# Attention scores from two 64-partition row tiles into two PSUM banks, with one maximum and one difference over both

## What was changed

The wq and wk columns, their biases and the rotation tables are put into another order of heads on the host, so that of each group of four heads two belong to each row half (partitions 0 to 63, 64 to 127). `kbd` has two blocks per group in place of four, at half the size; each 64-partition half has its own pair of blocks. A score product has K = 64 and 96 columns, and there are twelve per slot in place of six of 192 columns; the upper and lower row half write to different banks, six heads each. The mask is put in by four products of 288 columns with K = 64, in place of six of 192 with K = 128. The maximum and the difference are one instruction each over both banks (2 x 6 heads) in place of two each. ScalarE's copies of k keep their number and shape.

```diff
--- before.py
+++ after.py
@@ -71,10 +71,11 @@
     ang = (np.arange(S, dtype=np.float32)[:, None] * inv[None, :]).astype(np.float32)
     cos, sin = np.cos(ang), np.sin(ang)
     rope = np.zeros((P, TPG, 2, half), np.float32)
+    pairs = np.concatenate([head_at(c) * (HD // 2) + np.arange(HD // 2) for c in range(HEADS)])
     for t in range(TPG):
         place = (t * P + np.arange(P)) % S
-        rope[:, t, 0] = cos[place]
-        rope[:, t, 1] = sin[place]
+        rope[:, t, 0] = cos[place][:, pairs]
+        rope[:, t, 1] = sin[place][:, pairs]
     c["rope"] = rope.reshape(P, -1)
     mask = np.zeros((P, S), np.float32)
     causal = np.where(np.tril(np.ones((S, S), bool)), 0.0, -1.0e30).astype(np.float32)
@@ -99,6 +100,11 @@
 SMALL = SPARE0 + SPP
 
 
+def head_at(place):
+    g, r, j = place // 4, place // 2 % 2, place % 2
+    return r * (HEADS // 2) + 2 * g + j
+
+
 def slot_of_first_transposes(T):
     return 4 * (T // TPG - 1) + T % TPG
 
@@ -162,7 +168,7 @@
         identb_sb = sb("identb_sb", [P, P], BF16)
         rope_sb = sb("rope_sb", [P, TPG, 2, D // 2])
         mask_sb = sb("mask_sb", [P, S])
-        maskb_sb = sb("maskb_sb", [P, 4, S], BF16)
+        maskb_sb = sb("maskb_sb", [P, HEADS // 2, S], BF16)
         small_sb = sb("small_sb", [P, SMALL])
         orderf_sb = sb("orderf_sb", [P, P])
         order_sb = sb("order_sb", [P, P], BF16)
@@ -193,7 +199,7 @@
         qk = sb("qk", [P, 2, HEADS, 32])
 
         qT = sb("qT", [P, HG, GT + NPATCH])
-        kbd = sb("kbd", [P, HG, 4, GT])
+        kbd = sb("kbd", [P, HG, 2, GT])
         vbd = sb("vbd", [P, 2, 2, HEADS // 2, 2, HD + 1])
 
         sm = sb("sm", [P, HEADS * S])
@@ -260,7 +266,9 @@
         tok = sb("tok", [CR, E, CC], U32)
 
 
-        bank = [ctx.enter_context(nc.psum_tensor(f"bank{i}", [P, 512], F32)) for i in range(8)]
+        scores_ps = ctx.enter_context(nc.psum_tensor("banks01", [P, 2, 512], F32))
+        bank = [scores_ps[:, 0, :], scores_ps[:, 1, :]]
+        bank += [ctx.enter_context(nc.psum_tensor(f"bank{i}", [P, 512], F32)) for i in range(2, 8)]
         v_ps = bank[5][:, 0:D]
         xt0_ps, xt1_ps = bank[5][:, D:D + P], bank[5][0:D1, D + P:D + 2 * P]
         ow = HEADS * (HD + 1)
@@ -489,15 +497,19 @@
                 pe.wait_ge(s_qkT, 5 * (tile_of_slot(i) + 1))
                 if i >= 1:
                     pe.wait_ge(s_pT, 2 * i)
+                for r in range(2):
+                    half = slice(r * HALF, (r + 1) * HALF)
+                    for lo in (0, HALF):
+                        pe.matmul(bank[r][lo:lo + HALF, 0:HEADS // 2 * S], identb_sb[half, half],
+                                  maskb_sb[half, :, :].rearrange("p a b -> p (a b)"), start=True, stop=False)
                 for g in range(HG):
-                    o = bank[g // 2][:, (g % 2) * 4 * S:(g % 2 + 1) * 4 * S]
-                    for lo in (0, HALF):
-                        pe.matmul(o[lo:lo + HALF, :], identb_sb[:, lo:lo + HALF],
-                                  maskb_sb[:, :, :].rearrange("p a b -> p (a b)"), start=True, stop=False)
                     for two in range(2):
                         lo, at = two * HALF, (2 * (i % 4) + two) * S
-                        mm = pe.matmul(o[lo:lo + HALF, :].rearrange("p (j k) -> p j k", k=S),
-                                       qT[:, g, at:at + HALF], kbd[:, g, :, at:at + S], start=False, stop=True)
+                        for r in range(2):
+                            half = slice(r * HALF, (r + 1) * HALF)
+                            o = bank[r][lo:lo + HALF, g * 2 * S:(g + 1) * 2 * S]
+                            mm = pe.matmul(o.rearrange("p (j k) -> p j k", k=S), qT[half, g, at:at + HALF],
+                                           kbd[half, g, :, at:at + S], start=False, stop=(g == HG - 1))
                 mm.then_inc(s_sc, 1)
 
             def turn_probs(i):
@@ -745,7 +757,7 @@
                 if g >= 1:
                     act.wait_ge(s_sc, 4 * (g - 1) + 2 + t)
                 for j in js:
-                    act.copy(kbd[32 * j:32 * j + 32, :, j, t * P:(t + 1) * P],
+                    act.copy(kbd[32 * j:32 * j + 32, :, j % 2, t * P:(t + 1) * P],
                              bank[3][32 * j:32 * j + 32, 0:HG * P].rearrange("p (g k) -> p g k", g=HG)).then_inc(s_qkT, 1)
 
             def copy_q(T):
@@ -941,17 +953,12 @@
                 dve.wait_ge(s_sc, i + 1)
                 if i >= 1:
                     dve.wait_ge(s_exp, i)
-                sc8 = bank[0][:, 0:8 * S].rearrange("p (h k) -> p h k", k=S)
-                sc4 = bank[1][:, 0:4 * S].rearrange("p (h k) -> p h k", k=S)
-                sm3 = sm[:, :].rearrange("p (h k) -> p h k", k=S)
-                dve.tensor_reduce(mx[:, 0:8], sc8, AX.X, ALU.max).then_inc(s_mx, 1)
-                dve.tensor_reduce(mx[:, 8:12], sc4, AX.X, ALU.max).then_inc(s_mx, 1)
-                dve.wait_ge(s_mx, 2 * i + 1)
-                dve.tensor_tensor(sm3[:, 0:8, :], sc8, mx[:, 0:8].unsqueeze(2).to_broadcast([P, 8, S]),
-                                  ALU.subtract)
-                dve.wait_ge(s_mx, 2 * i + 2)
-                dve.tensor_tensor(sm3[:, 8:12, :], sc4, mx[:, 8:12].unsqueeze(2).to_broadcast([P, 4, S]),
-                                  ALU.subtract).then_inc(s_sh, 1)
+                sc = scores_ps[:, :, 0:HEADS // 2 * S].rearrange("p r (h k) -> p r h k", k=S)
+                mx2 = mx[:, :].rearrange("p (r h) -> p r h", r=2)
+                dve.tensor_reduce(mx2, sc, AX.X, ALU.max).then_inc(s_mx, 1)
+                dve.wait_ge(s_mx, i + 1)
+                dve.tensor_tensor(sm[:, :].rearrange("p (r h k) -> p r h k", r=2, k=S), sc,
+                                  mx2.unsqueeze(3).to_broadcast([P, 2, HEADS // 2, S]), ALU.subtract).then_inc(s_sh, 1)
 
             def attention(i):
                 dve.wait_ge(s_pv, i + 1)
@@ -1043,7 +1050,7 @@
             dve.wait_ge(s_ident, 16)
             dve.wait_ge(s_mask, 16)
             dve.tensor_copy(identb_sb[:, :], ident_sb[:, :])
-            dve.tensor_copy(maskb_sb[:, :, :], mask_sb[:, :].unsqueeze(1).to_broadcast([P, 4, S])).then_inc(s_maskb, 1)
+            dve.tensor_copy(maskb_sb[:, :, :], mask_sb[:, :].unsqueeze(1).to_broadcast([P, HEADS // 2, S])).then_inc(s_maskb, 1)
             norm1(0)
             statistics1(1)
             norm1(1)
@@ -1284,6 +1291,7 @@
     g = IMG // PATCH
     a = {k: np.asarray(v) for k, v in locals().copy().items() if isinstance(v, np.ndarray) or hasattr(v, "dtype")}
     flat = a["x"].reshape(B, g, PATCH, g, PATCH, CH).transpose(2, 4, 5, 0, 1, 3).reshape(PK, P, B * NPATCH)
+    by_place = np.concatenate([head_at(c) * HD + np.arange(HD) for c in range(HEADS)])
     by_parity = np.arange(D).reshape(HEADS // 2, 2, HD).transpose(1, 0, 2).reshape(-1)
     arrays = {
         "patches": flat.transpose(1, 0, 2),
@@ -1292,8 +1300,8 @@
         "tokb": np.tile(a["L0_tok_b"][None, :], (P, 1)),
         "tokw": a["L0_tok_W"].reshape(PK, P, D).transpose(1, 0, 2),
         "wqkv": np.concatenate([
-            np.concatenate([a["L0_attn_Wq"], a["L0_attn_Wk"], a["L0_attn_Wv"][:, by_parity]], axis=1),
-            np.concatenate([a["L0_attn_bq"], a["L0_attn_bk"], a["L0_attn_bv"][by_parity]])[None, :]], axis=0),
+            np.concatenate([a["L0_attn_Wq"][:, by_place], a["L0_attn_Wk"][:, by_place], a["L0_attn_Wv"][:, by_parity]], axis=1),
+            np.concatenate([a["L0_attn_bq"][by_place], a["L0_attn_bk"][by_place], a["L0_attn_bv"][by_parity]])[None, :]], axis=0),
         "wo": np.concatenate([a["L0_attn_Wo"], a["L0_attn_bo"][None, :]], axis=0),
         "gate": a["L0_ffn_gate_w"].T,
         "w13": a["L0_ffn_w13"].transpose(0, 2, 1).reshape(E * D, 2 * H),
```

## What the kernel has to compute

```python
q = rope(X @ Wq + bq); k = rope(X @ Wk + bk); v = X @ Wv + bv     # X: (32, 48, 192), 12 heads of 16
scores = jnp.einsum('bqhd,bkhd->bhqk', qh, kh) / jnp.sqrt(jnp.float32(hd))
scores = jnp.where(causal[None, None, :, :], scores, -jnp.inf)
weights = jax.nn.softmax(scores, axis=-1)
out = jnp.einsum('bhqk,bkhd->bqhd', weights, vh).reshape(B, S, D)
return out @ Wo + bo
```

## The kernel as it stood

| what | value |
|---|---|
| median of 3 runs | 317.95 us (317.9 to 319.46) |
| profiled execution: own time, span | 319.48 us, 317.6 us |
| TensorE busy | 268.7 us (85%) |
| VectorE busy | 170.9 us (54%) |
| ScalarE busy | 132.5 us (42%) |
| chain that ended last: scores product (L499) | 5% |

### Its profile

The page is one execution under the profiler, slowest core; times in us unless marked ns, Lnnn a source line. Parts: engine busy times, 40 slices in busy tenths (PEclk is TensorE's granted clock), DMA queues, the critical chain, the costliest instruction groups (busy, mean ns, idle before and its releaser), DMA issues.

```text
span 317.6 us, 6022 instructions
## 1 busy us (share of the span) xinstructions
PE 268.7 (85%) x2094; PEld 216.9 (68%) x2096; DVE 170.9 (54%) x531; ACT 132.5 (42%) x326; POOL 118.2 (37%) x140
## 2 busy tenths in 40 slices
PE   7768957999999999988733999999999999999900
PEld 3438735677768877766520479898989899989900
DVE  4552335457778767657773246465564647382200
ACT  1004146367566746673321163545363535443120
POOL 6012132122234543472686000816162535434370
PEclk9967989899999999999987799999999999999985
DMA  7290039801000210020112804657565575741231
GB/s 235 54 253 7 10 75 386 237 3 39 2 1 2 80 41 0 29 78 15 50 32 71 244 23 134 134 147 141 161 119 184 94 191 91 209 66 16 30 28 18
DMA packets 24542, 29.64 MB, mean 93 GB/s; under 512 B 3553, under 2 KB 21507, under 8 KB 24387
## 3 DMA queue, kind: packets, MB, share of 16 engines
q1 hardware_dynamic: 17955, 20.52, 23.3%
q0 software_dynamic: 5904, 8.48, 13.2%
q10 hardware_dynamic: 656, 0.30, 0.4%
HBM read 18.87 MB, written 10.08 MB: 91 GB/s over the span
## 4 chain that ended last, share of the span: by engine, by line
PE 63%; DVE 9%; issue 7%; DMA 7%; ACT 5%; POOL 5%; SPq 0%; DVEq 0%; ACTq 0%; POOLq 0%
PE bank L700 13%; PE bank L499 5%; DMA zs<-slots 4%; PE bank L438 3%; PE bank L469 3%; PE bank L524 3%; PE bank L460 3%; PE bank L684 3%; PE bank L685 3%; PE bank L677 3%; PE bank L678 3%; PE bank L681 3%; PE bank L461 3%; POOL slots L1216 2%; PE bank L484 2%
## 5 line engine op out<-in xcount | busy, mean ns | idle before, releaser
L1267 POOL DMA_INDIRECT out_rows<-yw,tok x32 | 51.7, 1614 | 85.2 <-ACT yw L866 77.9
L700 PE MATMUL bank<-w_sb,zero_sb 128*120 128x192 f32 x256 | 43.4, 328 | 1.0 <-DVE zero_sb L1141 0.5
L700 PEld LDWEIGHTS bank<-w_sb,zero_sb 128*120 128x120 f32 x256 | 41.4, 183 | 2.0 <-issue 1.9
L1141 DVE TENSOR_TENSOR zero_sb<-zero_sb,bank 128x480 f32<-128x480 f32 x32 | 20.9, 653 | 33.3 <-ACT zero_sb L857 33.3
L1191 POOL TENSOR_TENSOR qk<-rc,rs 128x192 f32<-128x192 f32 x24 | 13.7, 590 | 53.7 <-DVE rs L938 53.7
L857 ACT ACTIVATE zero_sb<-bank 128x480 f32<-128x480 f32 x32 | 18.3, 572 | 31.8 <-PE bank L685 31.8
L866 ACT ACTIVATE yw<-zero_sb,zs 120x192 f32<-120x192 f32 x32 | 12.8, 448 | 35.8 <-DVE zero_sb L1153 35.8
L1216 POOL DMA_INDIRECT slots<-rows,slot x24 | 24.7, 1028 | 7.2 <-issue 6.9
L428 PE MATMUL bank<-idle_sb 128*128 128x512 bf16 x55 | 18.4, 489 | 9.1 <-DMA slots<-rows,slot 4.4
L677 PE MATMUL bank<-z0h,wah 128*128 128x480 f32 x64 | 25.3, 395 | 0.4 <-ACT z0h L842 0.4
L684 PE MATMUL bank<-z,wbh 128*128 128x480 f32 x64 | 24.4, 381 | 0.3 <-DVE z L1133 0.3
(11 more groups left out here) (142 smaller groups left out, 585.5 us busy)
## 6 DMA issues: line engine op xcount, KB each, us to landing
rawa_sb<-in_w SPq DMA_DIRECT2D x8, 512.0 KB, 3.8
rawb_sb<-in_w SPq DMA_DIRECT2D x16, 256.0 KB, 4.8
w_sb<-in_w SPq DMA_DIRECT2D x8, 384.0 KB, 3.6
slots<-zero_sb POOLq DMA_DIRECT2D x1, 3030.0 KB, 11.9
zs<-slots SPq DMA_DIRECT2D x8, 378.8 KB, 4.6
patch_sb<-in_patches SPq DMA_DIRECT2D x1, 1152.0 KB, 6.8
out_rows<-h_all SPq DMA_DIRECT2D x4, 288.0 KB
tokw_sb<-in_tokw SPq DMA_DIRECT2D x1, 576.0 KB, 4.0
```

The source lines that it names most:

```text
L700: mm = pe.matmul(bank[6 + c // 2][0:CR, (c % 2) * D:(c % 2 + 1) * D], hT[:, m, c * CR:(c + 1) * CR], w2_sb[:, par, m, :], start=(m == 0), ...
L1267: pool.indirect_dma_start(out=out, out_offset=bass.IndirectOffsetOnAxis(ap=tok[:, e, c:c + 1], axis=0), in_=yw[:, c, :], in_offset=None, b ...
```

## Measured

| | kernel before | changed kernel |
|---|---|---|
| median | 318.36 us (315.76 to 319.85, 10 runs) | 310.8 us (307.48 to 315.32, 10 runs) |
| profiled execution: span, mean granted clock | 317.6 us, 0.941 | 308.8 us, 0.933 |
| TensorE, VectorE, ScalarE busy | 268.7, 170.9, 132.5 us | 259.5, 168.2, 132.6 us |

The medians are 7.6 us apart, 2.4%, against 3.8 us or 1.2% forecast. The ratio of 0.97 (95% interval 0.9651 to 0.9749) is that of the quicker executions: it leaves out those of the changed kernel that took over 1.5% longer than its quickest. A second comparison of the same two kernels, among the experiments, gave 0.9897 (0.9849 to 0.9945). Why one kernel has two such answers is a part of what follows.

What follows compares the result with a forecast made beforehand. The attention's waits were taken to run mostly through TensorE, at the start through VectorE's k-tile memset. Terms -1.6 - 0.7 - 1.6 = -3.9 us gave about 314 us; predicted 314.2 us, range 310.8 to 317.2.

Steps and rivals of the forecast that it cites:

- The score products: Attention slots: twelve products at 0.08 us, masks and hand-over make 1.34 us against 1.44; 0.1 us per slot, counted -1.6 us.
- The memset: Start, VectorE: half the elements take about 1.95 us instead of 3.90, first normalised tile about 1.6 us sooner; counted -1.6 us.
- The clock in the start: TensorE's start: a shorter idle gap may keep the granted clock full, up to 3 us; chance one in three, counted -0.7 us.
- Maximum and difference: Attention slots, VectorE: merged instructions take 1.5 us plus a hand-over against 1.55; path to the exponential unchanged, counted 0.
- The forecast's warning case, 324 us: Attention: row halves do not overlap and alternation breaks column overlap; 0.12 us a product, 8 us in all; slower chance 0.07.

## Afterwards

### Why the prediction was wrong

The forecast was 314.2 us, 3.8 us faster; measured were 310.8 us, 7.6 us faster by the medians (ratio 0.97, 0.9651 to 0.9749), twice the gain. The direction and two of the terms were right. The main cause of the gain is in the score products: they shorten the attention by 4 us (117.1 to 113.1 us from first to last scores), alike in all of its profiles, where the forecast had 1.6. The shorter memset adds 1.5 us, and most of the rest, which differs between executions, is TensorE's clock.

The score products, forecast at 0.1 us per slot, are the step that failed. The time of a 64-partition product of 96 columns was taken from the value products, 0.08 us each; twelve and the mask came to 1.34 us from first mask product to first maximum, against 1.44 before. Measured were 0.95 us (0.89 in some slots), 0.49 us less per slot: 24 passes follow each other every 0.025 us, a product every 0.05 us. The value products read 128 or 65 rows and alternate between two column halves only, one change in two products; the new score products go to four quadrants, two row halves by two column halves. With the same twelve products ordered so that the row halves came one after the other, the 24 passes took 0.89 us in place of 0.67, and the attention 115.3 us in place of 113.1. So 2.2 of the 4 us that the attention gained hang on alternating between the row halves (and with them the banks); the rest goes to smaller products and fewer mask products, which were not told apart. The order is not the whole miss. With the halves in turn a slot took 1.08 us from first mask to first maximum, so of the 0.39 us by which 1.34 was too much, the order explains 0.13. The other 0.26 are terms that were too large without it: about 0.07 us a product in place of 0.08, and 0.04 us from the last pass to VectorE in place of 0.2. The page "TensorE: Matmul & The Clock Gate" of the Trainium skill says, in Part 3 on packing small matmuls, that products in distinct row groups run concurrently and compose with column groups; the trace agrees, with 0.67 us where the row halves alternate and 0.89 us where they do not.

Nearly half of what the products saved did not arrive, and most of that became a new wait. Fifteen slots of 0.49 us are 7.4 us; the attention got 4 us. The slots go in cycles of four, and their periods (first mask product to first mask product) show where it went: before 7.36, 8.24, 7.03 and 6.35 us, after 6.87, 8.24, 7.04 and 6.01. In two of the four the full period stayed. There TensorE turns the next q and k right behind the scores, into banks that ScalarE is still copying k out of, so scores that end sooner only wait longer. The waits of TensorE between 50 and 138 us in the changed kernel, largest first (what waited, for what: us in total, times, longest):

```profile
PE bank L477 <- ACT kbd L760: 2.7, 6, 0.6
PE bank L536 <- ACT pT L790: 1.8, 4, 0.6
PE bank L556 <- ACT oT L799: 1.4, 3, 0.5
```

and in the kernel before between 60 and 149 us:

```profile
PE bank L524 <- ACT pT L778: 1.8, 4, 0.6
PE bank L544 <- ACT oT L787: 1.4, 3, 0.5
```

The last two of the changed kernel stand in both; the first, 2.7 us for the copies of k, is new. The order of the products shows the exchange: in a slot of 8.24 us these transposes waited 0.62 us in the changed kernel, and with the row halves in turn, where the scores end 0.22 us later, 0.39 us, and that slot took 8.23 us.

```profile
83.58 1.02 PE L477 MATMUL bank<-ident_sb,qk 128*128 128x128 f32 x6 [0.62 <-ACT kbd L760]
86.69 1.02 PE L477 MATMUL bank<-ident_sb,qk 128*128 128x128 f32 x6 [0.39 <-ACT kbd L760]
```

(The first line is of the changed kernel, the second of the one with the row halves in turn.) The page "TensorEngine Tiling (Array Packing)" of the Trainium skill, section "PSUM Bottleneck", warns that tiling speeds up TensorE and not the copying out of PSUM; the trace agrees, with the 2.7 us of waiting for the copies of k.

The memset, forecast to bring the first normalised tile 1.6 us sooner, was right: with the memset made long again in the changed kernel, the first tile was turned at 15.7 to 15.8 us in place of 14.25, 1.5 us.

The clock in the start, forecast at one chance in three of up to 3 us, came out as a matter of chance indeed, and was counted too low. From the first turned tile to the first scores it takes 10.7 to 11.5 us where the granted clock stays at 1.00 (2.4 GHz), and 13.5 to 15.2 us where it falls to 0.50 (1.2 GHz). Six profiles had the short wait (about 0.8 us) and no added work; three held the clock and three did not. Four had the long wait (2.3 us); none held it. These counts are small, but the mean granted clock is on record for every execution, and it agrees: four of the fourteen executions of the changed kernel in the first comparison had 0.945 to 0.950, and of the twenty with the long memset none had more than 0.929. The fall does not come at the end of the short wait: in those three profiles the first tile was still turned at full clock (0.33 us), and the clock fell about 2.4 us later. Ten added warm-up products of 512 columns in the long wait brought the stretch from 14.5 to 10.7 us and the kernel from 317.8 to 311.9 us. The forecast's step from a shorter gap to the clock is thus borne out as a change of odds, not as a rule.

Maximum and difference, forecast at nothing, were right: 1.54 us from first maximum to last difference after, 1.55 before; with one instruction for each bank put back, the attention took 113.1 us as with the merged ones.

What the forecast did not have at all is a second fall of the clock, behind the last scores. There TensorE idles 1.5 us for the router's step on VectorE, before and after alike. In the three profiles of the kernel before's attention the projection that follows ran at full clock (0.56 us); in four of the seven profiles with the new score products and nothing added there, it ran slow (0.95 to 0.98 us), and in three of these it took 34.7 us from last scores to the experts in place of 31 to 32. In these three the clock stayed at 0.50 for about 10 us; in the fourth, the changed kernel's first profile, it was back at 1.00 after 3.4 us, and the stretch took 31.9 us. With seven warm-up products in that wait the projection took 0.56 us and the stretch 31.8 us, and the kernel ran in 311.2 us, in comparison with 316.1 us without them, measured on another chip. The two ratios to the kernel before, 0.969 to 0.9791 and 0.9849 to 0.9945, don't overlap.

These two places explain why the unaltered changed kernel measured 310.8 us in one comparison and 316.1 in another. Its steady gain is 5.5 us: 1.5 of memset and 4 of attention. In the stretch from first turn to first scores 3 to 4 us more come where the clock stays full, and 1 to 1.7 us where it falls all the same (13.5 us, in comparison with 14.5 and 15.2 in the kernel before; a profile with the long memset had 13.5 too, so this may be chance); about 3 us go where the last slot loses the clock for long. The forecast had none of this last part. That its total of 3.8 us lies between the two measured gains, 7.6 and 2.9 us, is luck. In the first pair of profiles, 317.6 and 308.8 us, the parts are -3.9 us to the first turn (2 of them chance, as the first patch product of the kernel before ended at 11.0 us there and at 9.0 in its second profile), -3.5 with the clock in the start, -3.6 in the attention, +0.6 and +1.5 behind it. The +1.5 is within the scatter of that stretch: 136.9 and 138.6 us in the two profiles of the kernel before.

Open in part stays the long memset. With it the changed kernel measured 318.1 and 317.8 us, no faster to 0.4% faster than before, and both of its profiles were of the quickest executions (312.8 and 314.6 us), which kept the clock in the last slot. The other eighteen executions had mean granted clocks of 0.904 to 0.914, in comparison with 0.929 and 0.922 in these two and 0.912 in the profile of the changed kernel that lost the clock in both places; and 4 us of attention less 3 us in the last slot leave 1 us of gain, where 0.6 and 1.2 were measured. So they most likely lost it there too, though no profile shows it. The 39 executions of the kernel before never went below 0.920, so the loss seems to belong to the new score products; what in them makes the clock fall in a wait of the same length was not tried.

The forecast's warning case, 324 us, has a slip in its sum: by its own terms a slot with products of 0.12 us takes 0.35 us more than before, not 0.5, which gives 5.6 us and not 8. Nothing else hangs on it.

### What to carry to other kernels

A small product is not to be priced by another that takes more rows of the array or alternates over fewer parts of it: count how many row and column tiles consecutive instructions alternate over, and interleave them, since order alone was worth 2.2 us here. When TensorE gets faster inside a pipeline, look for the copy out of PSUM that stands just behind, as it takes a share of the gain (here 2.7 of 7.4 us). Where the total of one kernel comes out at two levels, divide its profiles at fixed events; a stretch whose work is unchanged and whose length has two values points to the clock, and a few products in the idle time ahead of it test that. A profile shows one execution, often not a typical one: compare its mean granted clock with those of the others before its parts are added up to the median.

### What the runs showed of the hardware

- TensorE took 24 passes of 64 x 64 weights and 96 float32 columns over four quadrants in 0.67 us, one every 0.025 us. With the row halves one after the other, and with them the banks, it took 0.89 us.
- The granted clock fell about 2.4 us after an idle time of 0.8 us in the start in some executions and not in others, and within or at the end of an idle time of 1.5 us in the last slot likewise, there for 3.4 us in one profile and for about 10 us in three. Filling the idle time with products kept it at 1.00 (2.3 us in the start, 1.5 us in the last slot), each time in the one profile taken.
- Executions of one unaltered kernel on one core ranged from 307.5 to 315.3 us, with mean granted clocks from 0.950 down to 0.908.
- One VectorE reduction over two PSUM banks (2 x 288 elements per partition) takes 0.75 us, and two over one bank each 0.81 us back to back, so crossing from one bank to the next costs nothing that these rows show.
